# Fused attention and expert kernel: prologue reordered, fewer transfers of row maxima, value product in halves

**Profile.** One profiled execution on the slowest core, in us unless ns is written; L12 is line 12 of the kernel. 1 busy time (PEld: TensorE's weight loads), 2 busy tenths in 40 slices (PEclk: granted clock), 3 DMA queues, 4 the chain that ended last, 5 costly groups with the idle time before them and its releaser, 6 DMA issues. The chain is left out here.

```text
span 1078.1 us, 16676 instructions
## 1 busy us (share of the span) xinstructions
PE 991.2 (92%) x5692; PEld 502.9 (47%) x5692; DVE 842.5 (78%) x1161; ACT 659.4 (61%) x1317; POOL 310.0 (29%) x348
## 2 busy tenths in 40 slices
PE   4996999999999999999999999997998879997867
PEld 3452433333333333333333333332346768996646
DVE  6577699899999999999999989995546664654786
ACT  2413677777777777777777777776745324553312
POOL 3285765000000041000000000025464830044553
PEclk9998699999999999999999999999888989998888
DMA  5799200006101101101011011020001224444211
GB/s 172 227 153 127 95 16 6 18 4 186 37 6 40 36 6 39 34 9 38 4 40 36 6 40 36 6 65 6 6 2 45 80 73 152 128 124 138 78 54 58
DMA packets 91911, 65.38 MB, mean 61 GB/s; under 512 B 50198, under 2 KB 79734, under 8 KB 91254
## 3 DMA queue, kind: packets, MB, share of 16 engines
q1 hardware_dynamic: 87126, 54.37, 20.9%
q0 software_dynamic: 3072, 8.39, 2.5%
q10 hardware_dynamic: 1632, 1.58, 0.4%
HBM read 34.93 MB, written 26.74 MB: 57 GB/s over the span
## 5 line engine op out<-in xcount | busy, mean ns | idle before, releaser
L1180 ACT ACTIVATE prob<-ps 128x512 f32<-128x512 f32 x1024 | 528.8, 603 | 172.6 <-PE ps L678 172.4
L1399 DVE TENSOR_REDUCE mxp<-ps 128x2 f32<-128x1024 f32 x480 | 564.6, 1219 | 66.8 <-PE ps L654 63.6
L678 PE MATMUL ps<-qst,kst 50*128 50x512 f32 x1024 | 370.9, 458 | 20.9 <-DMA qst<-nmp 18.6
L678 PEld LDWEIGHTS ps<-qst,kst 50*128 50x128 f32 x1024 | 170.2, 190 | 340.2 <-ACT prob L1180 279.9
L654 PE MATMUL ps<-kst,qst 48*128 48x512 f32 x960 | 290.8, 452 | 2.3 <-DVE mxp L1399 2.3
L706 PE MATMUL ps<-prob,vp 128*32 128x512 f32 x2048 | 280.0, 619 | 0.0
L654 PEld LDWEIGHTS ps<-kst,qst 48*128 48x128 f32 x960 | 119.6, 188 | 26.7 <-DVE mxp L1399 11.2
L1965 POOL CAST nmp<-nmT 128x32 fp32r<-128x32 f32 x16 | 3.4, 210 | 262.0 <-DVE nmT L1410 232.0
L2023 POOL TENSOR_TENSOR att_u<-o_x,rec 128x256 f32<-128x256 f32 x16 | 9.9, 621 | 238.5 <-DVE rec L1423 238.2
L706 PEld LDWEIGHTS ps<-prob,vp 128*32 128x32 f32 x2048 | 40.7, 109 | 66.1 <-ACT prob L1180 46.0
L1662 DVE TENSOR_TENSOR hdt<-ps,sgt 128x176 f32<-128x176 f32 x46 | 15.7, 340 | 54.5 <-ACT sgt L1235 38.8
(11 more groups left out here) (259 smaller groups left out, 1174.6 us busy)
## 6 DMA issues: line engine op xcount, KB each, us to landing
qst<-q_parts SPq DMA_DIRECT2D x96, 64.0 KB, 2.6
xg<-x_slots SPq DMA_DIRECT2D x46, 128.0 KB
y_slots<-ysb SPq DMA_DIRECT2D x46, 128.0 KB
x_slots<-zero SPq DMA_DIRECT2D x10, 512.0 KB, 3.2
kst<-k_parts SPq DMA_DIRECT2D x18, 256.0 KB, 12.2
k_parts<-parts SPq DMA_DIRECT2D x8, 512.0 KB, 4.2
q_parts<-parts SPq DMA_DIRECT2D x8, 512.0 KB, 8.5
qst<-nmp SPq DMA_DIRECT2D x256, 1.0 KB
```

The lines of the kernel that those rows point to most:

```text
L678: nc.tensor.matmul(ps[:, bank, :], kst[rows, GP * g + k // 2, P * t:P * (t + 1)], qst[rows, g, k // 2, :], start=True, stop=True).then_inc ...
L1180: nc.scalar.activation(prob[:, t % 2, k, :], ps[:, banks[(G * t + k) % len(banks)], :], ACT.Exp, scale=DH ** -0.5).then_inc(p_s, 1)
L1399: nc.vector.tensor_reduce(own, ps[:, 2 * p:2 * p + 2, :], AX.X, ALU.max).then_inc(mx_read, 1)
```

**Old kernel.**

- time, median of 3 runs: 1082.2 us (1080.02 to 1082.88)
- profiled execution, own time: 1079.85 us
- profiled execution, span: 1078.1 us
- TensorE matmul busy: 991.2 us (92%)
- VectorE busy: 842.5 us (78%)
- ScalarE busy: 659.4 us (61%)
- GpSimd busy: 310.0 us (29%)
- mean granted TensorE clock: 0.954

**Computes.**

```python
h = _layernorm(x) * (1 + ca) + sa
q, k, v = (h @ W + b).reshape(B, N, H, d)            # B, N, H, d = 1, 2048, 16, 16
scores = jnp.einsum('bnhd,bmhd->bnmh', q, k) / sqrt(d)
att = jax.nn.softmax(scores, axis=2)
x = x + ga * (jnp.einsum('bnmh,bmhd->bnhd', att, v) + h)
```

**Patch.** It has three parts.

Prologue: TensorE runs 16 matmuls on the identity before the first transposes. The four further columns of the modulation are computed right after the first projections and no longer in the ring of side work. VectorE takes the first columns and the first two residues earlier in its order. Where the side work has run out, a matmul whose result is not read takes its place beside the maxima. Unit 0 no longer waits at its start for the keys of groups 2 and 3 (nor for the second half of the ones); it waits for them at step 11.

Maxima: GpSimd splits the negated maxima before the transpose, so both parts lie in one tile and one transpose turns both. A transfer then moves both rows: 8 transfers for a unit in place of 16. VectorE's transpose of a unit follows the first reduction of the next one.

Value product: in units 2 to 12, steps 2 to 15, it is computed in two halves of 256 columns, one between the second and the third score and one after the fourth. The three banks rotate on across the seam of two units, so that a unit's first score waits for the exponential three before it and not for all.

```diff
-FILL = (... ("row", 0), ("row", 1), ("row", 2), ("col", 0)] ...
+FILL = (... ("row", 0), ("row", 1), ("row", 2)] ...
-MAX_LOADS = 2 * NM * NQ
+MAX_LOADS = 2 * NQ
@@ sync: store_max
-                    for m in range(NM):
-                        row = HALF * b + KR + m
-                        rows = qst[row:row + 1, slot, ...]
-                        for q in range(NQ):
-                            at_ = QD * q + MI // 2 * b
-                            sp.dma_start(rows[...], nmp[at_:at_ + MI // 2, m, :]).then_inc(nm_in, 16)
+                    row = HALF * b + KR
+                    rows = qst[row:row + NM, slot, ...]
+                    for q in range(NQ):
+                        at_ = QD * q + MI * b
+                        sp.dma_start(rows[...], nmT[at_:at_ + MI, :]).then_inc(nm_in, 16)
@@ tensor: prologue
             pe.wait_ge(consts, 1)
+            for _ in range(16):
+                nc.tensor.matmul(ps[:, 1, 0:P], ident[:], ident[:], start=True, stop=True)
             transposes(0, 0)
...
             project(4)
+            pe.wait_ge(mod_in, 32)
+            mod_columns(0, wmod_sb, 1, range(6, 10), mcol_ps)
@@ tensor: unit
                     if run and i == 0:
                         pe.wait_ge(q_in, (u + 3) * (16 * LOADS))
+                        if first:
+                            pe.wait_ge(kst_in[1], 32 * LOADS)
+                            pe.wait_ge(kst_one[1], 16 * 2 * NM)
...
-                        bank = banks[n % len(banks)]
-                        if n >= len(banks):
-                            pe.wait_ge(p_s, u * (G * MT) + n - len(banks) + 1)
+                        done = u * (G * MT) + n
+                        bank = banks[(done if len(banks) == 3 else n) % len(banks)]
+                        if len(banks) == 3 and done >= 3:
+                            pe.wait_ge(p_s, done - 2)
...
                     score(1)
+                    if t in halved:
+                        pe.wait_ge(p_s, u * (G * MT) + G * t)
+                        weigh_half(g if t else (g - 1) % NG, (t - 1) % MT, 0)
                     score(2)
                     next_maxima(1)
                     score(3)
-                    weigh_before()
+                    if t in halved:
+                        weigh_half(g if t else (g - 1) % NG, (t - 1) % MT, 1).then_inc(pv_s, 1)
+                    else:
+                        weigh_before()
...
+            def weigh_half(g, t, half):
+                cols = slice(CH // 2 * half, CH // 2 * (half + 1))
+                for k in range(G):
+                    last = nc.tensor.matmul(ps[VW * k:VW * (k + 1), 7, cols], vp[:, g, t, k, :], prob[:, t % 2, k, cols],
+                                            start=False, stop=False, skip_group_check=True)
+                return last
...
             def fill_beside():
                 if halves_left:
                     ...
+                    return
+                nc.tensor.matmul(ps[:, 7, 0:3 * P], wq_sb[:, 0, 0:P], hT[:, 0, 0:3 * P], start=True, stop=True)
...
-            pe.wait_ge(kst_in[1], 32 * LOADS)
             unit(0, 0, 2, first=True)
             for u in range(1, NU - 3):
-                unit(u, u % NG, 2)
+                unit(u, u % NG, 2, halved=range(2, MT) if u >= 2 else ())
@@ vector: prologue
             statistics(0, 1)
+            columns(0, 0, 0, 4, 1)
+            normalise(0, 1)
             dve.wait_ge(x_in_s[2], 16)
             statistics(0, 2)
-            normalise(0, 1)
-            columns(0, 0, 0, 4, 1)
             dve.wait_ge(x_in_s[3], 16)
             statistics(0, 3)
+            residue(0)
+            normalise(0, 2)
+            residue(1)
+            normalise(0, 3)
             dve.wait_ge(c_ready, 1)
             broadcast_c(0, cb)
-            normalise(0, 2)
-            normalise(0, 3)
-            for n in range(EASY):
+            for n in range(2, EASY):
                 residue(n)
+            columns(0, 1, 6, 10, 2)
@@ vector: turn_max, called after the next unit's first reduction
-                dve.wait_ge(nmx_s, v + 1)
-                    dve.wait_ge(nm_s, v)
-                nc.vector.transpose(nmT[:], nmx[:]).then_inc(nmT_s, 1)
+                dve.wait_ge(nm_s, v + 1)
+                    dve.wait_ge(nm_in, v * (16 * MAX_LOADS))
+                nc.vector.transpose(nmT[:], nmp[:].bitcast(F32)).then_inc(nmT_s, 1)
@@ gpsimd: split_max
-                pool.wait_ge(nmT_s, v + 1)
-                pool.wait_ge(nm_in, v * (16 * MAX_LOADS))
-                nc.gpsimd.tensor_copy(nmp[:, 0, :], nmT[:]).then_inc(nm_step, 1)
+                pool.wait_ge(nmx_s, v + 1)
+                    pool.wait_ge(nmT_s, v)
+                nc.gpsimd.tensor_copy(split[:, :, 0, :], src).then_inc(nm_step, 1)
                 pool.wait_ge(nm_step, v + 1)
-                nc.gpsimd.tensor_tensor(nmp[:, 1, :], nmT[:], nmp[:, 0, :].bitcast(F32), ALU.subtract).then_inc(nm_s, 1)
+                nc.gpsimd.tensor_tensor(split[:, :, 1, :], src, split[:, :, 0, :].bitcast(F32), ALU.subtract).then_inc(nm_s, 1)
```

More of the change, by code:

```diff
@@ L58 @@
 EASY = 5
-FILL = ([("i", n) for n in range(EASY, 10)] + [("row", 0), ("row", 1), ("row", 2), ("col", 0)]
+FILL = ([("i", n) for n in range(EASY, 10)] + [("row", 0), ("row", 1), ("row", 2)]
         + [("v", i) for i in range(8)] + [("i", n) for n in range(10, 16)])
 RING = [f for f in FILL if f[0] != "i"]
-ROWS_READ = RING.index(("col", 0)) + 1
+ROWS_READ = RING.index(("row", 2)) + 1
 AHEAD = 4
@@ L112, in build @@
         nmx, nmT = new("nmx", [P, QD]), new("nmT", [P, QD])
-        nmp = new("nmp", [P, NM, QD], F32R)
+        nmp = new("nmp", [P, QD], F32R)
         rec = new("rec", [P, MI])
@@ L264, in build @@
         kst_in = [sem(f"kst_in{g}") for g in range(1, 3)]
-        kst_one, q_in, nm_in = sem("kst_one"), sem("q_in"), sem("nm_in")
+        kst_one, q_in, nm_in = [sem(f"kst_one{i}") for i in range(2)], sem("q_in"), sem("nm_in")
         mx_ps, mx_read, nmx_s = sem("mx_ps"), sem("mx_read"), sem("nmx_s")
@@ L367, in key_ones @@
                                      .rearrange("p h t -> p (h t)").rearrange("p (a b) -> p a b", a=P),
-                                     ones[:, 0:P // 2]).then_inc(kst_one, 16)
+                                     ones[:, 0:P // 2]).then_inc(kst_one[half], 16)
             def load_k(g, sem_, cols=slice(0, T)):
@@ L388, in store_max @@
                 for b in halves:
-                    for m in range(NM):
-                        row = HALF * b + KR + m
-                        rows = qst[row:row + 1, slot, :, :].bitcast(F32).rearrange("p k (j n) -> p (k j) n", j=TPC)
-                        for q in range(NQ):
-                            at_ = QD * q + MI // 2 * b
-                            sp.dma_start(rows[:, :, QD * q:QD * (q + 1)],
-                                         nmp[at_:at_ + MI // 2, m, :].bitcast(F32)).then_inc(nm_in, 16)
+                    row = HALF * b + KR
+                    rows = qst[row:row + NM, slot, :, :].bitcast(F32).rearrange("p k (j n) -> p (k j) n", j=TPC)
+                    for q in range(NQ):
+                        at_ = QD * q + MI * b
+                        sp.dma_start(rows[:, :, QD * q:QD * (q + 1)], nmT[at_:at_ + MI, :]).then_inc(nm_in, 16)
             def move_attention(u, heads=range(G)):
@@ L465, in _ @@
             key_ones(1)
-            sp.wait_ge(nm_s, 1)
+            sp.wait_ge(nmT_s, 1)
             sp.wait_ge(q_in, 16 * LOADS * 2)
@@ L476, in _ @@
                     move_attention(v - G + 1)
-                sp.wait_ge(nm_s, v)
+                sp.wait_ge(nmT_s, v)
                 store_max(v - 1)
@@ L500, in _ @@
             move_attention(NU - 3)
-            sp.wait_ge(nm_s, NU)
+            sp.wait_ge(nmT_s, NU)
             store_max(NG - 1)
@@ L608, in ring @@
                         pe.wait_ge(wv_in, 32)
-                if which == "col":
-                    mod_columns(0, wmod_sb, bank, range(6, 10), ring_ps)
-                    return
                 for j in parts:
@@ L656, in maxima, with unit @@
                 last.then_inc(mx_ps, 1)
-            def unit(u, g, ahead, first=False, beside=None, banks=(4, 5, 6)):
+            def unit(u, g, ahead, first=False, beside=None, banks=(4, 5, 6), halved=()):
                 pe.wait_ge(nm_in, (u + 1) * (16 * MAX_LOADS))
@@ L671, in score @@
                         n = G * t + k
-                        bank = banks[n % len(banks)]
-                        if n >= len(banks):
-                            pe.wait_ge(p_s, u * (G * MT) + n - len(banks) + 1)
+                        done = u * (G * MT) + n
+                        bank = banks[(done if len(banks) == 3 else n) % len(banks)]
+                        if len(banks) == 3 and done >= 3:
+                            pe.wait_ge(p_s, done - 2)
+                        elif n >= len(banks):
+                            pe.wait_ge(p_s, done - len(banks) + 1)
                         elif n == 0 and not first:
```

(61 more changed lines are left out.)

**After the run.** Faster: a run takes 2.9% less time than it did.

Ten runs of each kernel: 1079.1 us before (1073.42 to 1084.13), 1048.32 us after (1042.75 to 1050.95). The ratio is 0.9706, with a 95% interval of 0.968 to 0.9732: about 31 us less.

A forecast was written before the change was run, and what follows sets the result against it. The prediction took the loop as a chain that VectorE would bind once halved; 1082.2 less 29 (eleven units), 3 (other seams) and 7 (prologue) gave 1043 us, stated as 1045, range 1031 to 1061.

The forecast's parts named there:

- The chain: Loop step: fourth score, first exponential's bank, 1.07 us product, next first score; halving removes about 0.5 us, 2.61 towards 2.1.
- What stops the step: Halved step: VectorE binds, with 2.36 us for a step's two reductions.
- VectorE's floor: Loop unit: 16 steps of 2.36 us of reductions plus 1.3 us of small operations, 39.1 us.
- 39.8 us a unit: Halved units: VectorE's 39.1 us plus an allowance for imperfect hand-overs, 2.6 us less than before.
- Eleven units, 29 us: Halved units: 2.6 us saved in each of 11 units, 29 us in all.
- The other units' seams, 3 us: Other units' seams lose part of the wait for maxima transfers (25.2 us in 15 waits) and the full bank drain: 3 us.
- The prologue, 7 us: Prologue: columns and first residues some 4 us earlier shift the transfer queue; fewer maxima transfers, shorter cold stretch: 7 us.
- The slower outcome that was feared: Halved steps: half-width products break score overlap, 2.8 us a step, 29 us added, about 1100 us; slower had chance 0.04.

**Why the prediction was right, and where its steps were not.**

The forecast was 1045 us; the kernel takes 1048.3, 30.8 us less than before where 37 to 39 were summed.

The main cause of the gain is the value product in halves, made possible by fewer transfers of the maxima. In the eleven halved units 27 of the 30 us of the two profiled executions are found, 42.39 to 39.94 us a unit. With the whole product put back the changed kernel took 1069.1 us: the halves are worth 21 us there. But the halves put alone into the kernel before gained nothing (ratio 1.0046, 1.0 to 1.0091), and the changed kernel with its 8 transfers cut into 16 again took 1103.5 us against 1081.6. The rest of the change pays without the halves, some 12 us; the halves pay only with the 8 transfers.

**The chain: right, but the room it gives: too large.** The forecast read a step as a chain: the fourth score waits for the first exponential, the whole product follows, and only then the next first score, so ScalarE idles 0.54 us. With half of the product moved before the third score about 0.5 us was to leave this chain. The step fell from 2.61 to 2.47 us, 0.14 less, and ScalarE's idle time to 0.16 us in each half step.

**What stops the step: wrong engine, near number.** The forecast had the chain fall towards 2.1 us and VectorE stop it at 2.36. With a quarter of VectorE's reductions left out the unit stayed at 39.94 us; with a quarter of the halved product left out a step fell to 2.26 us. TensorE sets the step. Two terms were wrong. The array's own work was not added up: 0.67 us for two scores and a pair of maxima and 0.57 us for a half product give 1.24 us twice. A whole product takes 0.99 us until the next score starts, so splitting it costs 0.15 us a step. And VectorE's floor was read too high: 2.36 us is the length of two overlapping reductions from the first start to the last end; the distance of their starts is 1.13 us, so two need 2.26 us. With its 1.3 us of small operations VectorE's floor is 37.5 us a unit and not 39.1; the run with the narrower product, in which VectorE was full, took 37.46. That 39.8 us a unit were forecast and 39.94 measured is luck: a limit that does not bind, read too high, stood where TensorE's own work stands (14 steps of 2.47 us and two whole ones of 2.61 make 39.8).

**Eleven units, 29 us: near in number**, 27.0 measured. But the saving was booked to the halves alone. By the runs about 1.8 us a unit are the halves (41.71 to 39.94) and 0.7 the seam and its transfers (42.39 to 41.71).

**The other units' seams, 3 us: the number met, the price of the transfers missed.** Units 1, 13 and 15 together gained 3.1 us (1.92, 0.55 and 0.65). But the transfers were priced by the waits of the kernel before, 25.2 us in 15, as a small term beside the halves, and they are what the halves depend on. The wait is what is left of a fixed time after six steps have passed: 16 transfers take some 11 us to issue, and the unit starts about 1 us behind them. It grows by as much as the steps shrink, from 0.47 us at most seams to 1.3 with the halves alone (six steps, 0.14 us shorter each). With the changed kernel's order, which turns the maxima later, and 16 transfers it was 2.0 us on average at each of ten seams, and behind nine of them the array's clock fell to half speed. In the changed kernel 8 transfers take 5.3 us to issue, and there is no such wait from unit 1 on. So the eight transfers that no longer exist are worth 55 us to this kernel (1103.5 to 1048.3), far more than they cost before.

**The prologue, 7 us: right in kind, 5.6 measured**, though other executions with the same code up to there put this gain anywhere from 4.2 to 9.1 us. Its first item is stored at 23.48 us and not 26.95, unit 0 starts 4.7 us earlier, and the wait at its start shrank from 6.39 to 2.66 us. The clock fell behind it all the same: it was 0.50 from about 107 to 120 us, where it had been so from about 102 to 125. The dummy matmuls end with the last maxima at about 102 us and do not cover that wait. What they brought by themselves was not tried, nor was any other part of the prologue.

**Not foreseen: unit 14 lost 2.3 us** (46.48 to 48.78). With fewer transfers in front of it the load of the down weights was issued 7.1 us ahead of unit 13's output transpose and not 2.7, so GpSimd's product on them started 4.2 us behind that transpose and not 9.9, and its later work came earlier too. Before, its 12.5 us of rounding began at 744.68 us, when the four VectorE normalisations (741.43 to 742.8) were over; now it began at 707.83, within a microsecond of them, and they took 13.84 us in place of 1.38. With GpSimd made to wait for them the unit took 46.45 us. The kernel then took 1042.1 us, of which 2.3 us of gain are shown to come from this.

**The slower outcome that was feared** was that eight products of half width cost more than half each. They do, 0.57 us against half of 0.99, but this is 0.15 us a step, and the chain gave back more.

**What to carry to other kernels.**

When a loop is sped up, list every deadline in it that is a fixed time, such as transfers issued some steps ahead. A wait of half a microsecond that costs nothing in the slow loop grows by the whole gain of the fast one, and here also cost the array its clock.

Read an engine's floor from the distance between starts when it is never kept waiting, not from the length of a merged pair, and add up TensorE's own work before naming another engine as the next limit. Then look at what an earlier event on an idle engine will now run beside.

**What the runs showed of the hardware.**

- The granted clock fell to 0.50 (1.2 GHz) behind short waits in full matmul traffic. In the changed kernel with 16 transfers a wait of 1.81 us before 326.95 us was followed by about 9 us at 0.50; in the kernel with the halves alone, 1.34 us of waiting before 238.86 were followed by slow matmuls from about 241. In the kernel before, a wait of 1.23 us before 198.92 was followed by about 3 us at 0.50, while behind eleven waits of 0.42 to 0.82 us and one of 1.06 between 242 and 708 us the clock stayed at 1.00. It does not follow from the wait alone: behind one of 1.86 us, before 549.05 in the kernel with 16 transfers, it stayed at 1.00 too.
- In the one profiled execution of the kernel with the halves alone two of the eleven units took 67 us: from 415 to 480 us the clock was 0.50 although TensorE's row is full in every window. Its work did not bring the clock back there, while after other waits it came back within about 10 us. The Trainium skill ("TensorE: Matmul & The Clock Gate", Part 1) says that throttled is the default state and activity releases it; the 9 us stretches agree, the 65 us stretch does not show it. Why is open.
- VectorE's tensor-with-scalar operations from SBUF to SBUF (128 x 256, fp32) were held up for as long as GpSimd's operations ran: 13.84 us for four beside 12.5 us of GpSimd work, 1.38 us without it, 1.89 us with only 0.73 us of it beside. The reductions, which read PSUM, kept their pace beside a GpSimd product of 8.96 us (2.36 us for two). The Trainium skill ("GPSIMD Engine Reference", section 1, Specifications) lists GpSimd's SBUF interfaces as shared with VectorE, with contention for VectorE's two-port modes or two SBUF inputs. The hold-up in the trace agrees with shared interfaces; in which mode the normalisations run, no row shows.
- Eight products of 32 columns of weights take 0.99, 0.57 and 0.46 us for 512, 256 and 192 moving columns until the next score starts: by these three an estimate of about 1.65 ns a column and 0.15 us fixed for the group.
- SyncE took 10.84 us to issue 16 transfers of the maxima and 5.27 us for 8 of twice the bytes: about 0.66 to 0.68 us each at either size.
